# Norms by a short scan, reciprocals by logarithm, weights turned by the host, and new orders on every engine of a hybrid layer

### What does this kernel compute?

```python
# landmark attention: 16 heads, 64 landmarks, 6 iterations
denom = jnp.max(jnp.sum(K, axis=-2), axis=-1)[..., None, None]
V = K.swapaxes(-1, -2) / denom
for _ in range(n_iter):
    KV = K @ V
    V = 0.25 * V @ (13.0 * I - KV @ (15.0 * I - KV @ (7.0 * I - KV)))
...
L = softmax(q @ k_l.T); P = _iterative_inv(softmax(q_l @ k_l.T)); N = softmax(q_l @ k.T)
y = (L @ (P @ (N @ v))) @ W_proj
...
# ffn
y = real(ifft(fft(x) @ w)) + bias
...
# mamba
x_, res = split(x @ W_in); x_conv = silu(conv(x_) + conv_b)
delta, Bm, Cm = split(x_conv @ W_x); delta = softplus(delta @ W_dt + b_dt)
state = exp(delta * A) * state + delta * Bm * u;  y_t = sum(state * C_t)
y = ((y + u * D) * silu(res)) @ W_out
...
x = x + attn(layernorm(x)); x = x + ffn(layernorm(x))
x = x + mamba(layernorm(x)); x = x + ffn(layernorm(x))
```

### What does the change do?

- x is loaded by sequence, and its statistics, norm and first rstd are taken by sequence. x transposed comes from the host and is no longer made on TensorE and ScalarE.
- The Newton step of a norm is an addition, which needs the variance alone, and a scan over four elements for each tile.
- W_proj, W_out and the first columns of W_x come transposed from the host. The products of weights are formed ahead of the iterations, but W_out M behind the last cube (`fold_late`).
- The reciprocal of the sums of L becomes a logarithm and an exponential on ScalarE and a Newton step on VectorE; the factor of K's softmax is applied on GpSimd.
- x is added to the attention's projection, and x2 to that of the mamba block, as a product with the identity in PSUM; the statistics read PSUM, and the bias is added on VectorE (before: on GpSimd).
- The last product with C is made in quarters, the last gate in halves, and the sum and the projection out follow by parts.
- All four orders and the fillers are new.

```diff
-IDLE = {"x": (9, 1), "xn": (8, 9), "K": (1, 0), "N": (2, 1), "Y0": (0, 0), ...
+IDLE = {"x": (14, 0), "xn": (2, 0), "K": (0, 0), "N": (0, 0), "Y0": (0, 0), ...
...
 # PE order, as far as the last cubes
-        x/0 xn/0 x/1 xn/1 landmarks/0 landmarks/1 K/0 v/0 K/1 v/1 N.0/0 N.0/1 N.1/0 N.1/1 NT.0/0 NT.0/1 NT.1/0 NT.1/1
-        sums/0 N_values/0 sums/1 w/0 N_values/1 Y0/0 w/1 L.0/0 turn_weights/0 Y0/1 square.0/0 square.0/1 fold_back/0
-        cube.0/0 cube.0/1 square.1/0 square.1/1 cube.1/0 LT.0/0 cube.1/1 square.2/0 square.2/1 cube.2/0
-        fold_projections/0 L.1/0 square.3/0 cube.2/1 cube.3/0 L.0/1 square.3/1 square.4/0 LT.1/0 cube.3/1 cube.4/0
-        square.4/1 square.5/0 LT.0/1 L_sums/0 cube.5/0 L.1/1 cube.4/1 L_values/0 proj/0 square.5/1 f/0 LT.1/1 cube.5/1
+        xn/0 xn/1 landmarks/0 landmarks/1 K/0 v/0 K/1 N.0/0 v/1 N.1/0 N.0/1 N.1/1 NT.0/0 NT.1/0 NT.0/1 sums/0 NT.1/1
+        sums/1 N_values/0 N_values/1 w/0 turn_weights/0 w/1 Y0/0 L.0/0 fold_back/0 Y0/1 fold_projections/0 square.0/0
+        L.0/1 square.0/1 cube.0/0 LT.0/0 square.1/0 cube.0/1 cube.1/0 L.1/0 square.1/1 square.2/0 cube.1/1 cube.2/0
+        LT.0/1 square.2/1 square.3/0 cube.2/1 cube.3/0 L.1/1 square.3/1 square.4/0 cube.3/1 cube.4/0 LT.1/0 square.4/1
+        square.5/0 cube.4/1 cube.5/0 L_sums/0 L_values/0 square.5/1 proj/0 LT.1/1 f/0 cube.5/1 L_sums/1 L_values/1
...
             def project_y(b, _):
+                pe.wait_ge(I["xT_in"], 16 * B)
+                pe.wait_ge(S["zp_ready"], b + 1)
...
+                for t in range(TT):
+                    pe.matmul(bank(b, 2)[:, t * C:(t + 1) * C], xT[b][:, t * P:(t + 1) * P], ident,
+                              start=(t == 0), stop=False)
                 pe.wait_ge(S["yT_ready"], b + 1)
-                project(bank(b, 2), (yT[b], wproj[:, :])).then_inc(S["proj_ps"], 1)
+                for t in range(TT):
+                    mm = pe.matmul(bank(b, 2)[:, t * C:(t + 1) * C], yT[b][:, t * P:(t + 1) * P], wproj[:, :],
+                                   start=False, stop=(t == TT - 1))
+                mm.then_inc(S["proj_ps"], 1)
...
             def fold_projections(b, _):
                 pe.wait_ge(I["M_sb"], 1)
-                pe.matmul(bank(SPARE, 0)[:, 0:P], wprojT, ffnM[:, :], start=True, stop=True)
+                pe.matmul(bank(SPARE, 0)[:, 0:P], wprojT, ffnM[:, :], start=True, stop=True).then_inc(I["projM_ps"], 1)
+
+            def fold_late(b, _):
+                pe.wait_ge(S["zp_ready"], SPARE + 1)
+                pe.wait_ge(I["M_sb"], 1)
                 for d in range(DT):
...
 # ScalarE
-                act_link(act, act.activation(r[:, 0, :], var, ACT.Ln, bias=const("eps")))
-                act.activation(r[:, 1, :], r[:, 0, :], ACT.Exp, scale=-0.5).then_inc(rs_ready[n], 1)
+                act_link(act, act.activation(r[:, :, 8], var, ACT.Ln, bias=const("eps")))
+                act.activation(r[:, :, 2:5], r[:, :, 8:9].broadcast_to([P, r.shape[1], 3]), ACT.Exp, scale=-0.5
+                               ).then_inc(rs_ready[n], 1)
...
+            def L_sums(b, _):
+
+                act.wait_ge(S["Ls_ps"], b + 1)
+                act_link(act, act.activation(rsumL[b][:, :], bank(b, 0)[:, 0:T], ACT.Ln))
+                act.activation(rsumL[b][:, :], rsumL[b][:, :], ACT.Exp, scale=-1.0).then_inc(S["rsumL_ready"], 1)
...
 # GpSimd
+            def K_times(b, _):
+                pool.wait_ge(S["rsumK_ready"], b + 1)
+                pool.tensor_tensor(Kw[b][:, :, 0:NL], Kw[b][:, :, 0:NL], spread(rsumK[b][:, :], NL), ALU.mult
+                                   ).then_inc(S["K_ready"], 1)
...
 # VectorE
-                dve_link(dve, dve.scalar_tensor_tensor(out=r[:, 2, :], in0=var, scalar=EPS, in1=r[:, 1, :],
-                                                       op0=ALU.add, op1=ALU.mult))
-                dve_link(dve, dve.tensor_tensor(r[:, 0, :], r[:, 2, :], r[:, 1, :], ALU.mult))
-                dve_link(dve, dve.scalar_tensor_tensor(out=r[:, 3, :], in0=r[:, 0, :], scalar=3.0, in1=r[:, 1, :],
-                                                       op0=ALU.subtract, op1=ALU.mult))
+                dve.wait_ge(var_ready[n], b + 1)
+                ins = dve.tensor_scalar(c[:, :, 1], var, EPS, None, ALU.add)
+                dve.wait_ge(rs_ready[n], b + 1)
+                dve_link(dve, ins)
+                for t in range(c.shape[1]):
+                    ins = dve.tensor_tensor_scan(r[:, t, :], c[:, t, 0:4], c[:, t, 4:8], 0.0, ALU.mult, ALU.add)
+                dve_link(dve, ins)
...
             def L_rows(b, _):
-                dve.wait_ge(S["Ls_ps"], b + 1)
-                dve_link(dve, dve.reciprocal(rsumL[b][:, :], bank(b, 0)[:, 0:T]))
+                dve.wait_ge(S["rsumL_ready"], b + 1)
+                dve_link(dve, dve.tensor_tensor(errL[b][:, :], bank(b, 0)[:, 0:T], rsumL[b][:, :], ALU.mult))
+                dve_link(dve, dve.scalar_tensor_tensor(out=errL[b][:, :], in0=errL[b][:, :], scalar=2.0,
+                                                       in1=rsumL[b][:, :], op0=ALU.subtract, op1=ALU.mult))
...
+            def add_bias(n, b, dst, k):
+
+                statistics([rows_of(b, k)[:, t, :] for t in range(TT)], st[n][b], mv[n][b], var_ready[n])
+                dve.wait_ge(I["ffn_in"], 16 * NFFN)
+                dve_link(dve, dve.tensor_tensor(dst[b][:, :, :], rows_of(b, k),
+                                                bias_b[:, :].unsqueeze(1).broadcast_to([P, TT, C]), ALU.add))
...
+                for d in range(DT):
+                    for n in range(NQ):
+                        dve.tensor_tensor(hc[b][:, k % 2, d, n, :], hst[b][:, k % 2, d, n, :],
+                                          bank(b, 1)[:, n * T:(n + 1) * T], ALU.mult).then_inc(E["last_hc"][b], 1)
...
-                dve.tensor_tensor(ym[b][:, :, :], bank(b, 0).rearrange("p (d t) -> p d t", t=T), sres[b][:, :, :],
-                                  ALU.mult).then_inc(S["ym_ready"], 1)
+                for d in range(DT):
+                    dve.tensor_tensor(ym[b][:, d, :], bank(b, 0)[:, d * T:(d + 1) * T], sres[b][:, d, :], ALU.mult
+                                      ).then_inc(S["ym_ready"], 1)
...
 # host
+    arrays["xT"] = _np.ascontiguousarray(arrays["L0_attn_a_x"].transpose(0, 2, 1))
+    arrays["turned"] = _np.ascontiguousarray(_np.stack(
+        [arrays["L0_attn_a_W_proj"].T] + [w.T for w in _np.split(arrays["L0_attn_b_W_out"], DT)], axis=1))
```

More of the change, by code:

```diff
@@ L42 @@
     "PE": """
-        x/0 xn/0 x/1 xn/1 landmarks/0 landmarks/1 K/0 v/0 K/1 v/1 N.0/0 N.0/1 N.1/0 N.1/1 NT.0/0 NT.0/1 NT.1/0 NT.1/1
-        sums/0 N_values/0 sums/1 w/0 N_values/1 Y0/0 w/1 L.0/0 turn_weights/0 Y0/1 square.0/0 square.0/1 fold_back/0
-        cube.0/0 cube.0/1 square.1/0 square.1/1 cube.1/0 LT.0/0 cube.1/1 square.2/0 square.2/1 cube.2/0
-        fold_projections/0 L.1/0 square.3/0 cube.2/1 cube.3/0 L.0/1 square.3/1 square.4/0 LT.1/0 cube.3/1 cube.4/0
-        square.4/1 square.5/0 LT.0/1 L_sums/0 cube.5/0 L.1/1 cube.4/1 L_values/0 proj/0 square.5/1 f/0 LT.1/1 cube.5/1
[L48 to L51, removed]
+        xn/0 xn/1 landmarks/0 landmarks/1 K/0 v/0 K/1 N.0/0 v/1 N.1/0 N.0/1 N.1/1 NT.0/0 NT.1/0 NT.0/1 sums/0 NT.1/1
[3 more added lines that the diff above has]
+        square.5/0 cube.4/1 cube.5/0 L_sums/0 L_values/0 square.5/1 proj/0 LT.1/1 f/0 cube.5/1 L_sums/1 L_values/1
+        norm/0 fold_late/0 conv/0 proj/1 f/1 res/0 x2T/0 delta/0 bc/0 norm/1 conv/1 res/1 b.0/0 x2T/1 duT/0 c.0/0
+        delta/1 b.1/0 bc/1 c.1/0 sum.0/0 drive.2/0 c.2/0 b.0/1 b.3/0 sum.1/0 duT/1 c.0/1 sum.2/0 c.3/0 drive.1/1 c.1/1
+        c.4/0 b.2/1 sum.0/1 c.2/1 drive.4/0 c.3/1 b.5/0 drive.3/1 sum.3/0 b.4/1 sum.1/1 sum.4/0 c.5/0 sum.2/1
+        drive.6/0 c.6/0 c.4/1 drive.5/1 c.5/1 sum.3/1 b.7/0 b.6/1 sum.4/1 c.6/1 sum.5/0 sum.6/0 b.7/1 c.7/0 sum.5/1
         sum.6/1 c.7/1 sum.7/0 sum.7/1 out/0 out/1 g/0 g/1
@@ L54 @@
     "ACT": """
[L55 to L59, removed]
@@ L60 @@
-        decay.2/0 bc/1 soft/1 diag.1/1 diag.3/1 c.1/0 diag.6/0 c.2/0 decay.0/1 duT/1 decay.3/0 c.0/1 decay.1/1
-        decay.4/0 c.1/1 c.3/0 decay.2/1 decay.3/1 c.4/0 decay.5/0 c.2/1 diag.5/1 c.5/0 c.3/1 decay.4/1 decay.6/0 c.4/1
-        decay.5/1 decay.6/1 c.6/0 decay.7/0 c.5/1 c.6/1 decay.7/1 c.7/0 out/0 out/1
+        rstd0/0 rstd0/1 xn/0 xn/1 landmarks/0 q/0 q/1 landmarks/1 v/0 K_exp/0 v/1 K_exp/1 N.0/0 N.1/0 N.0/1 NT.0/0
+        N.1/1 NT.0/1 NT.1/0 NT.1/1 w/0 w/1 turn_weights/0 fold_back/0 fold_projections/0 Yc.0/0 L_sub.0/0 Yc.0/1
@@ new lines @@
+        LT.0/0 Yc.1/0 Yc.1/1 Yc.2/0 L_sub.0/1 Yc.2/1 LT.0/1 Yc.3/0 L_sub.1/0 Yc.3/1 Yc.4/0 Yc.4/1 Yc.5/0 LT.1/0
+        L_sums/0 L_sub.1/1 proj/0 Yc.5/1 LT.1/1 stats/0 L_sums/1 norm/0 fold_late/0 conv/0 v_gate/0 res/0 proj/1 x2T/0
+        res_gate/0 delta/0 stats/1 soft/0 bc/0 norm/1 diag.2/0 decay.0/0 conv/1 res/1 v_gate/1 decay.1/0 x2T/1 c.0/0
+        duT/0 delta/1 decay.2/0 bc/1 res_gate/1 soft/1 diag.4/0 c.1/0 diag.1/1 c.2/0 decay.3/0 decay.0/1 decay.1/1
```

(68 more changed lines are left out.)

166 lines of the change are left out of this document (78 added, 88 removed).

### Where does the old version spend its time?

The page is one execution under the profiler, slowest core; times in us unless marked ns, Lnnn a source line. Parts: engine busy times, 40 slices in busy tenths (PEclk is TensorE's granted clock), DMA queues, the critical chain, the costliest instruction groups (busy, mean ns, idle before and its releaser), DMA issues. The chain is left out here.

```text
span 161.5 us, 3732 instructions; the slowest of 8 cores (159.8 to 161.5 us)
## 1 busy us (share of the span) xinstructions
PE 147.8 (92%) x1518; PEld 103.6 (64%) x1519; DVE 129.9 (80%) x209; ACT 89.5 (55%) x213; POOL 64.0 (40%) x58
## 2 busy tenths in 40 slices
PE   7999998999999999989879787877999999999992
PEld 2488585688997799668557565553485566444491
DVE  0666699776745995898988869999969999999683
ACT  3154695042536074226078869999799489750020
POOL 7028800006256342402010000509439959699130
PEclk9999999999999999999999789998799999999999
DMA  5781000000000000000000000000000000000002
GB/s 123 196 182 6 4 0 0 6 0 6 4 4 0 4 4 4 0 4 0 0 0 4 0 0 0 4 0 4 0 0 0 2 0 0 0 4 0 0 0 65
DMA packets 5009, 2.55 MB, mean 16 GB/s; under 512 B 2112, under 2 KB 4736, under 8 KB 4992
## 3 DMA queue, kind: packets, MB, share of 16 engines
q1 hardware_dynamic: 4992, 2.31, 6.6%
HBM read 2.05 MB, written 0.26 MB: 14 GB/s over the span
## 5 line engine op out<-in xcount | busy, mean ns | idle before, releaser
L1013 POOL TENSOR_TENSOR arena<-arena,c_sb 128x1024 f32<-128x1024 f32 x15 | 35.1, 2367 | 28.3 <-DVE arena L1287 18.6
L1287 DVE TENSOR_TENSOR_SCAN arena<-arena,PS 128x1024 f32<-128x1024 f32 x16 | 36.0, 2276 | 1.8 <-PE PS L620 1.7
L660 PE MATMUL PS<-arena,tb 128*128 128x512 f32 x64 | 31.4, 622 | 1.0 <-POOL arena L1013 1.0
L476 PEld LDWEIGHTS PS<-work 64*64 64x64 f32 x832 | 27.4, 133 | 4.6 <-issue 3.9
L476 PE MATMUL PS<-work 64*64 64x72 f32 x832 | 29.4, 224 | 0.1
L992 POOL TENSOR_TENSOR work<-work 128x576 f32<-128x576 f32 (+1 forms) x12 | 14.6, 1229 | 33.4 <-DVE work L1127 30.2
L896 ACT ACTIVATE arena<-delta,negA 128x255 f32<-128x255 f32 x64 | 26.7, 502 | 0.0
L660 PEld LDWEIGHTS PS<-arena,tb 128*128 128x128 f32 x64 | 11.5, 197 | 11.4 <-issue 8.8
L740 ACT ACTIVATE work<-work 128x576 f32<-128x576 f32 (+1 forms) x12 | 7.2, 607 | 17.4 <-DVE work L1135 17.4
L627 PE MATMUL PS<-bcs,pick_s 128*128 128x256 bf16 x52 | 9.6, 279 | 3.3 <-ACT c_sb L740 2.0
L1271 DVE TENSOR_TENSOR PS<-PS,du 128x1024 f32<-128x1024 f32 x10 | 11.9, 1219 | 0.6 <-PE PS L627 0.5
(11 more groups left out here) (184 smaller groups left out, 242.8 us busy)
## 6 DMA issues: line engine op xcount, KB each, us to landing
df<-in_dft SPq DMA_DIRECT2D x1, 320.0 KB, 5.0
xin<-in_L_attn_a_x SPq DMA_DIRECT2D x1, 256.0 KB, 3.5
win<-in_L_attn_b_W_in SPq DMA_DIRECT2D x1, 256.0 KB, 4.4
convw_b<-in_L_attn_b_conv_w SPq DMA_DIRECT2D x1, 256.0 KB, 4.5
out_x<-x SPq DMA_DIRECT2D x2, 128.0 KB, 1.9
wqkv<-in_L_attn_a_W_attn SPq DMA_DIRECT2D x1, 192.0 KB, 5.2
tb<-in_tab SPq DMA_DIRECT2D x1, 154.0 KB, 3.2
wout<-in_L_attn_b_W_out SPq DMA_DIRECT2D x1, 128.0 KB, 4.6
```

The lines of the kernel that those rows point to most:

```text
L476: mm = pe.matmul(pairs(b)[h, q, c0:ZC], lhs[b][h, q, 0:NL], rhs[b][h, q, c0:ZC], start=True, stop=True)
L660: mm = pe.matmul(bank(b, 0), ident, hc[b][:, k % 2, :, n, :], start=(k == 0 and n == 0), stop=(k == NU - 1 and n == NQ - 1))
L1013: pool.tensor_tensor(hc[b][:, k % 2].rearrange("p d n t -> p d (n t)"), hst[b][:, k % 2].rearrange("p d n t -> p d (n t)"), c_sb[b][:, k % ...
L1287: dve.tensor_tensor_scan(flat(hst[b][:, k % 2]), flat(dA[b][:, k % 2]), flat(driven(b)), 0.0, ALU.mult, ALU.add).then_inc(E["h_ready"][b], 1)
```

### What were the times without the change?

| | before |
|---|---|
| median of 3 runs | 163.14 us |
| the profiled execution's own time | 163.24 us |
| its span on the slowest core | 161.5 us |
| TensorE matmuls busy | 147.8 us (92%) |
| VectorE busy | 129.9 us (80%) |
| ScalarE busy | 89.5 us (55%) |
| GpSimd busy | 64.0 us (40%) |
| DMA moved | 2.55 MB |
| mean granted TensorE clock of the cores | 0.979 to 0.989 |

### What was expected?

It took TensorE's queue to bound the iterations and VectorE's chain the way to the scans; 0.7 + 1.2 + 1.2 + 0.6 + 0.3 + 0.3 - 0.3 = 4.0 us, 163.1 to 159.1 us, 8 in 10 between 156.8 and 161.4.

### Faster or slower?

Change in run time: -2.8%.

The changed kernel takes 158.64 us (median of 4 runs, 157.92 to 159.59), the kernel before 163.15 us; the ratio is 0.9723 (0.9663 to 0.9782). The profiled execution took 159.08 us, its slowest core (3) has a span of 157.3 us.

What follows compares the result with a forecast made beforehand.

Steps and rivals of the forecast that it cites:

- Iterations: In the iterations: five weight transposes and their copies go, the out-projection product moves behind; about 1.2 us of a full TensorE.
- From the first yT to the first scan: From the last cube to the scans: VectorE's chain was taken as the bound, busy 16.27 of 18 us.
- Adding x on TensorE: Ahead of the statistics: the 0.42 us addition goes, but the bias comes to VectorE behind them; 0.3 us gain.
- Reciprocal: Behind the iterations: two operations of about 0.45 us replace each 1.76 us reciprocal on VectorE; 1.2 us on the path.
- Norms: Three norms on the path: two short scans replace three linked 0.16 us operations; about 0.2 us each, 0.6 us gain.
- Start: Before the first rstd: by sequence, half the statistics and aggregates and some of x's transfer go; about 0.7 us gain.
- K's softmax on GpSimd: Multiply of K and mamba weights on GpSimd: may delay a sum or a cube; 0.3 us taken off.
- Tail: At the tail: gate halves overlap out products, against four more matmul passes per sequence and VectorE's bias; 0.3 us net gain.
- Scans and clock: In the scans: all work stays, so what is won ahead of them should mostly carry through to the end.
- The rival of the prediction: TensorE's lower clock in three or four more stretches, beside new waits in scans: costs 6 us, 165 us; slower at 0.05.

### Why was the prediction right in time and wrong in its reasons?

The forecast was 159.1 us by a sum of operations made shorter, with the new orders taken as neither gain nor loss. The time came out at 158.64 us, inside the range, but the sum is not what happened, and that the two numbers lie so near is luck. Below, a "drop" is a stretch in which TensorE was granted its lower clock, and a stretch is clean on cores that had none in it.

**The main cause is the new orders, and not the operations by themselves.** With all operations and fillers of the change but the orders of before, the kernel took 162.67 us, a ratio of 0.9986 (0.9958 to 1.0015) to before: no difference clear of noise, and 0.5 us on undisturbed cores (spans of 158.7 against 159.2 us). The new orders up to the last attention values alone bring that to 160.01 us, those behind alone to 161.40 us, both to 158.64 us. The step that failed is to add up savings of operations while leaving the lists of the engines as they are: each engine runs its list in order, and at the places looked at a shorter operation was followed by a wait. Where the first reciprocal was, VectorE waited 1.48 us for ScalarE, against 0.62 us for TensorE before; the second one's saving ended in a wait of 0.76 us for TensorE, and the conv behind it started 9.05 us after the first yT, as before. The opposite would be wrong too. Under the new orders the reciprocal and the Newton step are worth about 0.9 and 0.7 us of the way to the first scan. And the new front order seems to need the operations, since weights transposed by the host are what lets the products stand ahead of the iterations; that is argued, as no run has new orders over old operations.

**Iterations, 1.2 us forecast from transposes and products taken off TensorE's queue.** From the first product of the iterations to the first yT the time fell by 2.7 us, from 40.43 to 37.75 us, and rose by 0.4 us ahead of it, where the products now stand. The operations alone did not shorten the stretch (40.59 us): the transposes were gone, but at the old place TensorE went from 30.98 to 34.25 us on the products of weights and on a wait of 1.05 us for ScalarE's copy of them. With the new front orders the stretch ahead is 1.2 us longer (23.29 against 22.07 us) and this one 2.8 us shorter, and neither those products nor that wait is in it. The term was too small, and the transposes that it counted gave nothing by themselves. The front orders were tested as a whole; no run moves the products alone.

**From the first yT to the first scan, seen as operations of VectorE only.** The clean stretch is 26.65 us before, 26.6 us with the operations alone, 25.43 us with the change. Under the old orders VectorE still subtracts L's maximum for sequence 1 (1.22 us) between the first yT and the statistics behind it; under the new ones it does so ahead of yT, while ScalarE takes the logarithm.

**Adding x on TensorE, 0.3 us forecast.** With the operations under the old orders the first statistics start 1.47 us behind the first yT and not 1.92 us, but the bias (0.39 us) takes that back: the use of their result starts 3.79 us behind yT against 3.87 us. With a shorter Newton step in the same stretch, the term was at most about 0.1 us there; no run puts it back alone.

**Reciprocal, 1.2 us forecast.** Putting it back costs about 0.9 us between the first norm and the first scan, and 1.1 us of the time, to 159.71 us, a part of which can be drops of the clock. The first reciprocal costs the 0.6 us forecast for each, the second 0.3 us. The mechanism was right under the new orders, the size a little high; under the old ones the saving became the waits named above.

**Norms, 0.6 us forecast.** With the three linked operations back the way to the first scan is 0.67 us longer, the time 159.23 us. The size was right, the count was not: it was 0.2 us for each of three norms, but 0.62 us lie between the first yT and the first scan, where the step is done four times, about 0.16 us each.

**Start, 0.7 us forecast.** Loading x by sequence moves the table of constants behind it in the queue. The first norm waited for the table and not for x, on every core of the six kernels that load in this order; its start went from 7.17 to 6.98 us in the median of the cores and from 7.17 to 7.86 us on the slowest core, and the other five have medians of 6.4 to 6.9 us. Issuing the table first made the wait one for x, and the time 158.41 us, the same. The step that failed is that only x's load was counted; the wait for the table takes a part of the gain that varies from core to core.

**K's softmax on GpSimd, 0.3 us loss forecast.** No loss can be seen: with the operations alone the way to the first product of the iterations is 0.8 us shorter than before, but that includes the new fillers and leaves out the transposes of x, so a small loss could hide in it; no run puts the fillers back. The weights of conv and D, which GpSimd now makes between the iterations, were done at 58.08 us, and its next subtraction waited for VectorE until 58.39 us: no delay there either.

**Tail, 0.3 us gain forecast.** It got 0.1 us longer, 8.91 to 9.00 us, and with the old tail orders 0.65 us longer (9.56 us). With the change the statistics of the first sequence start 4.26 us behind the last scan and not 4.81 us, those of the second 5.67 us and not 5.92 us. But the bias, 0.39 us on VectorE between the statistics and their use, takes back more than the 0.25 us won for the second sequence, with which the kernel ends. The products of x2 with the identity, 0.61 us for each sequence, stand in TensorE's queue between the last sum and the products with W_out. The prediction named both and set them too low.

**Scans and clock, no gain forecast.** On the slowest core they took 52.00 us before and 50.38 us after. On cores that, like these two, had a drop just ahead of them, clean scans take 50.39 us before and 50.38 us after, so the 1.6 us are one drop of TensorE's clock. The new back orders mostly avoid it: the clock dropped in the scans on 14 of 24 profiled cores with old orders behind and on 2 of 40 with new ones. Beside that, cores without any drop take 50.88 us for the scans with new operations under old back orders and 50.38 us under the new ones, which the forecast left out. The comparison of 50.39 with 50.38 us does not show this 0.5 us, since before the change no profiled core was without a drop. The rival of the prediction, a lower clock in more stretches, was the wrong way round.

What decides whether a core drops is open. The Trainium skill, "TensorE: Matmul & The Clock Gate", section What's actually happening, says that the clock is gated between 1.2 and 2.4 GHz by how busy TensorE has been of late. The traces fit that only in part: before the change one core dropped right behind a window in which TensorE was busy 2.72 of 4 us, and another, busy 2.70 us in the same window, kept the full clock. The slowest core of the changed kernel was busy 3.04 of 4 us in such a window and had no drop in the scans either.

### What carries over to other kernels?

Where every engine runs a fixed list, price a change as operations times places: run the new operations under the old lists before crediting them, because here they gave 0.4 us alone, inside the noise, and the new lists over them 4.0 us. Look whether small work that nobody waits for, such as products of weights, can stand outside the loop that the fullest engine bounds; here 1.2 us more ahead of the loop went with 2.8 us less in it. In a kernel timed by its slowest core, compare clean and dropped cores apart; here 1.6 us of what looked like faster scans on the slowest core was one clock drop less.

### What was not expected of the hardware?

- The drop in the scans depends on the order of the list: the profiled clock dropped there on 14 of 24 cores with old orders behind and on 2 of 40 with new ones. The price of one drop varies: under old back orders the scans of a core with one took 51.04 to 52.02 us, against 50.87 to 50.96 us on cores without any, and 51.85 to 52.04 us against 50.39 to 50.52 us on cores that had already dropped ahead of the scans. Two drops in the scans made them 52.8 us against 50.4 us.
- Under the old back orders the scans were 0.4 to 0.5 us shorter on cores that had dropped ahead of them (50.40 against 50.88 us with all operations of the change); under the new ones they took 50.38 us either way.
- The start of the first norm varies by 1.5 us between cores of one execution (6.37 to 7.86 us), from loads issued at the same times.
- A scan over four elements for two tiles takes 0.24 us together, while three linked operations on 2 elements take 0.16 us each and start 0.2 us apart.
